# A graph layer and a mixture of experts in one kernel: own orders for the opening and the end, identity products on TensorE, float32 downs for the last group, routing of the first and last group on VectorE, the bias in one product

**Profile.** How to read it: one execution, slowest core, us unless ns; L and a number is a source line. 1 busy time by engine, 2 the same in 40 slices (tenths; PEclk the granted TensorE clock), 3 DMA queues, 4 the chain that set the end, 5 groups by cost and what they waited for, 6 DMA issues and landing times.

```text
span 355.6 us, 6774 instructions
## 1 busy us (share of the span) xinstructions
PE 327.0 (92%) x1715; PEld 272.7 (77%) x1715; DVE 296.0 (83%) x961; ACT 246.2 (69%) x480; POOL 190.1 (53%) x285
## 2 busy tenths in 40 slices
PE   0859879999999999999999999999999999998785
PEld 0738668887888878888878888888888788886653
DVE  2546778979997999989898989999998989999483
ACT  1263747878685977879686869687797868676471
POOL 4433726375763838284665748384737567324300
PEclk9995969999999999999999999999999999999699
DMA  6520370918254462818162654628191726152541
GB/s 189 148 89 3 78 248 6 307 48 269 89 163 168 135 224 64 293 31 293 60 231 95 179 177 137 219 78 277 31 301 56 257 85 219 41 183 86 145 147 32
DMA packets 38363, 52.30 MB, mean 147 GB/s; under 512 B 2386, under 2 KB 30148, under 8 KB 38340
## 3 DMA queue, kind: packets, MB, share of 16 engines
q1 hardware_dynamic: 38016, 51.83, 45.6%
q10 hardware_dynamic: 324, 0.21, 0.3%
HBM read 47.57 MB, written 4.46 MB: 146 GB/s over the span
## 4 chain that ended last, share of the span: by engine, by line
PE 39%; POOL 22%; issue 16%; DVE 9%; DMA 8%; ACT 3%; SPq 1%; POOLq 0%; DVEq 0%; ACTq 0%
PE bankY L931 11%; PE bankH L931 9%; DMA adj_sb<-in_adj 8%; PE bankB L931 8%; PE bankA L931 7%; POOL rs L429 4%; POOL adj_sb L297 3%; POOL rs L411 3%; POOL xb L420 3%; DVE gc L825 2%; POOL c_parts L474 2%; POOL ve L427 2%; PE bankT L945 2%; PE bankA L988 2%; DVE z L767 1%
## 5 line engine op out<-in xcount | busy, mean ns | idle before, releaser
L833 DVE TENSOR_TENSOR gc_lo<-gc,gc_hi 128x512 fp32r<-128x512 f32 x128 | 86.4, 689 | 19.3 <-ACT gc_hi L609 19.2
L599 ACT ACTIVATE g_sb<-bankH,mb1T 128x512 f32<-128x512 f32 x128 | 87.2, 682 | 16.8 <-PE bankH L931 15.4
L825 DVE TENSOR_TENSOR gc<-g_sb,c_bc 128x512 f32<-128x512 f32 x128 | 88.4, 704 | 2.7 <-DMA c_bc<-c_row 2.7
L609 ACT ACTIVATE gc_hi<-gc 128x512 fp32r<-128x512 f32 x128 | 75.3, 625 | 3.3 <-DVE gc L825 2.4
L297 POOL TENSOR_TENSOR adj_sb<-adj_sb,diag 128x256 f32<-128x256 f32 x30 | 25.4, 867 | 82.8 <-DMA adj_sb<-in_adj 79.8
L931 PE MATMUL bankH<-zT_hi,w_lo 128*128 128x512 f32 x128 | 57.6, 450 | 0.4 <-ACT g_sb L599 0.4
L931 PE MATMUL bankY<-gc_hi,w_lo 128*128 128x512 f32 x128 | 52.8, 413 | 1.9 <-DVE gc_lo L833 1.0
L931 PE MATMUL bankH<-zT_lo,w_hi 128*128 128x512 f32 x128 | 51.4, 401 | 0.0
L931 PE MATMUL bankH<-zT_hi,w_hi 128*128 128x512 f32 x128 | 51.1, 400 | 0.0
L931 PE MATMUL bankY<-gc_lo,w_hi 128*128 128x512 f32 x128 | 50.9, 398 | 0.0
L931 PE MATMUL bankY<-gc_hi,w_hi 128*128 128x512 f32 x128 | 50.8, 397 | 0.0
(11 more groups left out here) (131 smaller groups left out, 648.2 us busy)
## 6 DMA issues: line engine op xcount, KB each, us to landing
c_bc<-c_row SPq DMA_DIRECT2D x64, 512.0 KB, 5.9
adj_sb<-in_adj SPq DMA_DIRECT2D x16, 512.0 KB, 7.6
x_sb<-in_x SPq DMA_DIRECT2D x16, 256.0 KB, 6.6
out<-o_sb SPq DMA_DIRECT2D x16, 256.0 KB, 2.3
w_sb<-in_L_ffn_w SPq DMA_DIRECT2D x2, 512.0 KB, 8.0
c_row<-c_whole SPq DMA_DIRECT2D x16, 16.0 KB, 1.4
mb_sb<-in_L_ffn_b SPq DMA_DIRECT2D x12, 4.0 KB
W_sb<-in_L_gnn_W ACTq DMA_DIRECT2D x1, 128.0 KB, 4.7
```

What stands on the lines that cost most here:

```text
L599: nc.scalar.activation(g_sb[:, e, :], bankH[e % 2][:], ACT.Gelu, bias=mb1T[:, e:e + 1]).then_inc(g_ready, 1)
L609: nc.scalar.activation(gc_hi[:, e % DEPTH, :], gc[:, e % DEPTH, :], ACT.Copy).then_inc(hi_ready, 1)
L825: nc.vector.tensor_tensor(gc[:, e % DEPTH, :], g_sb[:, e, :], c_bc[:, i.parity, e, :], ALU.mult).then_inc(gc_ready, 1)
L833: nc.vector.tensor_tensor(gc_lo[:, e % DEPTH, :], gc[:, e % DEPTH, :], gc_hi[:, e % DEPTH, :].bitcast(F32), ALU.subtract).then_inc(lo_read ...
```

**Starting point.**

- Median of 3 runs: 355.48 us (354.16 to 358.41)
- Profiled execution: 357.44 us, span 355.6 us
- TensorE (PE) busy: 327.0 us, 92% of the span
- VectorE (DVE) busy: 296.0 us, 83%
- ScalarE (ACT) busy: 246.2 us, 69%
- GpSimd (POOL) busy: 190.1 us, 53%
- Mean granted TensorE clock: 0.964 of full speed

**Reference program.**

```python
# x: 32 x 256 x 128, adj: 32 x 256 x 256
def layernorm(x): ...            # over the last axis, no scale
def gnn(x, adj, eps, W1, b1, W2, b2):
    h = (1.0 + eps) * x + einsum('bnm,bmd->bnd', adj, x)
    return relu(h @ W1 + b1) @ W2 + b2            # 128 -> 256 -> 128
def moe(tokens):                                  # 8 experts, top 2
    probs = softmax(tokens @ router_w.T)
    rw, re = top_k(probs, 2)
    rw = rw / max(rw.sum(-1), 1e-12)
    combine = zeros(N, 8); combine[n, re[n]] = rw[n]
    out = tokens
    for e in range(8):
        h = gelu(tokens @ w1[e] + b1[e])          # exact gelu, 128 -> 128
        out = out + combine[:, e:e+1] * (h @ w2[e] + b2[e])
    return out
x = x + gnn(layernorm(x), adj, ...)
x = x + moe(layernorm(x))
```

**Patch.** The opening (two iterations) and the end (two iterations and the drain) are taken out of the shared lists on every engine and written out step by step; the loop's lists are reordered too. The bias goes as one product of 512 columns: the three parts of the transposed weights are copied by a transfer into 24 lines (`c_lines`), zeros fill the rest. TensorE gets ten `keep_busy` products of the identity in the opening. For groups 0 and 15 the combine weights are computed by VectorE. The downs of group 15 are plain float32 products straight into the output's layout, so `high`, `low`, the copy of the result and the output transposes fall away for it. The lists of GpSimd, ScalarE, VectorE and the transfers are reordered in the same way as TensorE's, of which the core is shown.

```diff
+            def write_lines(i):
...
+                sp.wait_ge(cT_ready, i.count(1, 1))
...
+                after(sp, bias_done, i.count(1, 0))
+                sp.dma_start(c_lines[0:LINES, :].bitcast(F32), cT[:].bitcast(F32)).then_inc(lines_in, 16)
...
-            sp.dma_start(x_sb[:, 0], rows(first, x_rows)).then_inc(x_in[0], 16)
+            sp.dma_start(adj_sb[:, 0], rows(group[0], adj_rows)).then_inc(adj_in[0], 16)
             sp.dma_start(eps1[:], eps.partition_broadcast(P)).then_inc(eps_landed, 16)
-            sp.dma_start(adj_sb[:, 0], rows(first, adj_rows)).then_inc(adj_in[0], 16)
...
+            sp.dma_start(x_sb[:, 1], rows(group[1], x_rows)).then_inc(x_in[1], 16)
+            sp.wait_ge(adj_in[0], 16)
+            sp.dma_start(adj_sb[:, 1], rows(group[1], adj_rows)).then_inc(adj_in[1], 16)
...
+            def combine_weights(n):
...
+                step(1, nc.vector.scalar_tensor_tensor(tilt[:], first_e[:], -0.5, wide(th[:]), ALU.add, ALU.mult))
...
+                step(2, nc.vector.scalar_tensor_tensor(c_parts[:, WHOLE].rearrange("p e t -> p t e"), tilt[:], 0.5,
+                                                       chosen[:], ALU.add, ALU.mult))
...
+                step(3, nc.vector.tensor_copy(both.bitcast(F32R), whole.unsqueeze(1).to_broadcast([P, 2, PART])))
...
+            def last_output(m):
+
+                dve.wait_ge(down_done, m.count(E, E))
+                dve.wait_ge(bias_done, m.count(1, 1))
...
+                nc.vector.tensor_tensor(o_sb[:], bankY[:].rearrange("p (t d) -> p t d", t=T), res[:, m.parity],
+                                        ALU.add).then_inc(o_ready, 1)
...
-                pe.wait_ge(cT_ready, i.count(1, 1))
+                pe.wait_ge(lines_in, i.count(16, 16))
                 if i.k is None and i.c == 0:
                     pe.wait_ge(mb2_split, 2)
+                mm(bankY[:], mb2[:], c_lines[:], False, False).then_inc(bias_done, 1)
+
+            def last_down(i, e):
+
+                pe.wait_ge(gc_ready, i.count(E, e + 1))
+                if e == 0:
+                    pe.wait_ge(yT_ready, i.count(1, 0))
+                    mm(bankY[:], zeros[:], zT_hi[:, i.parity], True, False)
                 for t in range(T):
-                    mm(bankY[:, t * P:(t + 1) * P], mb2[:, t, :], cT[:], False, False)
+                    done = mm(bankY[:, t * D:(t + 1) * D], gc[:, e % DEPTH, t * P:(t + 1) * P], w2_sb[:, e, :],
+                              False, e == E - 1 and t == T - 1)
+                done.then_inc(down_done, 1)
...
+            def keep_busy(bank):
+
+                mm(bank[:], ident[:], ident[:].unsqueeze(1).to_broadcast([P, T, P]), True, True)
+
             pe.wait_ge(pool_const, 2)
+            keep_busy(bankH[1])
+            keep_busy(bankH[1])
...
+            keep_busy(bankH[1])
+            adj_transposes(group[0], 0)
+            adj_transposes(group[0], 1)
+            keep_busy(bankH[1])
+            aggregate(group[0])
+            keep_busy(bankH[1])
+            adj_transposes(group[1], 0)
+            adj_transposes(group[1], 1)
             pe.wait_ge(setup_dve, SETUPS)
...
+            ffn1(group[0], 0)
+            ffn1(group[0], 1)
             pe.wait_ge(W2_landed, 16)
...
+            ffn2(group[0])
+            keep_busy(bankH[1])
+            aggregate(group[1])
+            adj_transposes(group[2], 0)
+            keep_busy(bankH[1])
+            adj_transposes(group[2], 1)
+            keep_busy(bankH[1])
+            z_transposes(group[0])
+            ffn1(group[1], 0)
+            ffn1(group[1], 1)
+            router(group[0])
+            up(group[0], 0)
+            up(group[0], 1)
+            ffn2(group[1])
+            up(group[0], 2)
+            weight_transpose(group[0])
...
             def iteration(i):
                 a, b, n, f = i.at(-2), i.at(-1), i.at(1), i.at(2)
...
+                router(i)
+                aggregate(n)
+                output_transposes(a)
+                down(b, 0)
                 up(i, 0)
                 up(i, 1)
-                down(b, 0)
-                output_transposes(a)
-                bias(b)
-                adj_transposes(f, 0)
...
             run(pe, iteration)
...
+            router(group[15])
+            up(group[15], 0)
+            up(group[15], 1)
+            output_transposes(group[13])
+            down(group[14], 0)
+            up(group[15], 2)
+            up(group[15], 3)
+            bias(group[14])
+            up(group[15], 4)
+            weight_transpose(group[15])
+            down(group[14], 1)
+            up(group[15], 5)
+            down(group[14], 2)
+            down(group[14], 3)
...
+            last_down(group[15], 5)
+            last_bias(group[15])
+            last_down(group[15], 6)
+            last_down(group[15], 7)
```

More of the change, by code:

```diff
@@ L272, in run, with last @@
                 iteration(Step(k, 5))
-            for c in range(GROUPS - 4, GROUPS + 2):
+            for c in range(GROUPS - 4, GROUPS - 2):
                 iteration(Step(None, c))
+        group = [Step(None, c) for c in range(GROUPS)]
         def opened(s, groups):
             return s.k is None and s.c < groups
+        def last(s):
+            return s.k is None and s.c == GROUPS - 1
         def absent(s):
@@ L360, in _ @@
             sp.dma_start(w2_sb[:], w2.rearrange("e f d -> f e d")).then_inc(w2_landed, 16)
[L361 to L367, removed]
+            load(group[2], rows(group[2], x_rows), rows(group[2], adj_rows))
+            load(group[3], rows(group[3], x_rows), rows(group[3], adj_rows))
+            write_row(group[0])
+            read_rows(group[0], 0)
+            read_rows(group[0], 1)
+            read_rows(group[0], 2)
+            write_lines(group[0])
+            read_rows(group[0], 3)
+            write_row(group[1])
+            read_rows(group[1], 0)
             def iteration(i):
@@ L390, in _ @@
             run(sp, iteration)
+            read_rows(group[13], 1)
+            read_rows(group[13], 2)
+            read_rows(group[13], 3)
+            store(group[12], rows(group[12], out_rows))
+            write_row(group[14])
+            write_lines(group[13])
+            read_rows(group[14], 0)
+            read_rows(group[14], 1)
+            read_rows(group[14], 2)
+            write_lines(group[14])
+            read_rows(group[14], 3)
+            write_row(group[15])
+            read_rows(group[15], 0)
+            read_rows(group[15], 1)
+            store(group[13], rows(group[13], out_rows))
+            write_lines(group[15])
+            read_rows(group[15], 2)
+            read_rows(group[15], 3)
+            store(group[14], rows(group[14], out_rows))
+            store(group[15], rows(group[15], out_rows))
             sp.wait_ge(o_stored, 16 * GROUPS)
@@ L494, in _ @@
             assert const.n == DIAG
[L495 to L499, removed]
-            pool.wait_ge(b2_landed, 16)
[L501 to L504, removed]
+            ln1_rstd(group[0])
+            pool.wait_ge(b2_landed, 16)
+            add_bias(group[0])
+            pool.wait_ge(self_added, NC)
+            add_self(nc.gpsimd, pool, group[1])
+            ln1_rstd(group[1])
+            add_self(nc.gpsimd, pool, group[2])
+            add_bias(group[1])
+            ln2_rstd(group[0])
+            residual(group[0])
+            add_self(nc.gpsimd, pool, group[3])
+            ln1_rstd(group[2])
+            add_bias(group[2])
+            ln2_rstd(group[1])
+            gap_first(group[1])
+            combine_weights(group[1])
             def iteration(i):
@@ L508, in iteration @@
                 residual(b)
[L509 to L513, removed]
+                ln1_rstd(n)
+                add_bias(n)
+                ln2_rstd(i)
+                gap_first(i)
                 add_self(nc.gpsimd, pool, f)
-                gap_first(i)
                 combine_weights(i)
             run(pool, iteration)
+            residual(group[13])
+            ln1_rstd(group[15])
+            add_bias(group[15])
+            ln2_rstd(group[14])
+            gap_first(group[14])
+            combine_weights(group[14])
+            residual(group[14])
+            ln2_rstd(group[15])
+            residual(group[15])
         @block.scalar
@@ L636, in _ @@
[L636 to L640, removed]
+            adjT_copy(group[0], 0)
+            adjT_copy(group[0], 1)
+            aT_copy(group[0])
+            adjT_copy(group[1], 0)
+            adjT_copy(group[1], 1)
+            act.wait_ge(setup_dve, SETUPS)
+            hidden_relu(group[0], 0)
+            hidden_relu(group[0], 1)
+            normalise(group[1])
             act.wait_ge(w1_landed, 16)
@@ L642, in _ @@
             nc.scalar.activation(w1_hi[:], w1_sb[:], ACT.Copy).then_inc(w_high, 1)
-            z_high(first)
-            hidden_relu(second, 0)
-            hidden_relu(second, 1)
             act.wait_ge(w2_landed, 16)
```

(223 more changed lines are left out.)

264 lines of the change are left out of this document (161 added, 103 removed).

**Predicted.** The prediction took TensorE to bound the middle, with gains mainly where it waits or runs at a lower clock, in the opening and at the end. 355.5 - 6 - 2.4 - 5 = 342 us, between 335 and 350.

**After the run.** Run time went down by 4.0%.

The changed kernel takes 338.69 us (median; 338.15 to 338.93), the kernel before 354.82 us beside it: a ratio of 0.9598, with a 95% interval from 0.9525 to 0.9672. The profiled executions are 336.4 and 355.6 us long, 19.2 us apart; the median gain is 16.1 us, since the profiled execution of before, at 357.44 us, was a long one.

The account below looks back on a forecast made before the run.

Parts of the forecast that it names:

- The opening: From 20 to 50 us: about half of 12.5 us lost by TensorE comes back, 6 us.
- both mechanisms named: Opening: identity products fill waits so the clock may stay at 2.4 GHz, and the first routing leaves GpSimd; 6 us with interleaving.
- the hope that the clock stays up: Opening: identity products fill TensorE's waits so that the clock may stay at 2.4 GHz; part of the 6 us.
- The middle: TensorE, busy nearly all the time, can gain little; one bias product for four saves 0.15 us in 16 groups, 2.4 us.
- The end: From 330 us on: 6 of 11.1 us back by VectorE routing and dropped steps, about 1 us lost to float32 downs; 5 us.
- The counter case: Loop's new order: TensorE waits 1.2 us more per group for ScalarE or VectorE; 19 us lost, 361 us; slower: chance 0.05.
- The three terms: Forecast gains over the whole kernel: opening 6 us, bias 2.4 us in 16 groups, end 5 us.

**Why the prediction was right.**

The forecast was 342 us with a range from 335 to 350 us; the changed kernel takes 338.69 us against 354.82 us. The profiled executions differ by 19.2 us, of which 6.4 us come from the opening, 5.9 us from the middle and 7.0 us from the end. The gain has no single cause; the largest single one shown is the last group's float32 downs, which need no splits, with 4.2 to 5.2 us. The new order of the loop's lists gives 3.0 to 3.8 us, and moving the first routing off GpSimd 3.8 us between medians, of which 2.6 us lie between the routers of groups 0 and 1 in the profiled executions. Identity products that run in TensorE's waits in the opening gave 4.5 us on the one chip where the kernel ran with and without them. The float32 downs and the moved routing have one kind of cause: steps that GpSimd or VectorE had to do ahead of what TensorE needed next no longer hold it up. For the loop's order this is shown for 0.9 to 1.7 us only.

- **The opening, forecast 6 us: 6.4 us, by both mechanisms named, but the closeness is partly luck.** The forecast took half of what TensorE lost from 20 to 50 us, for identity products in the waits and for the routing off GpSimd. Between executions of the changed kernel and of four variants that leave the opening alone, this opening took 62.5 to 65.2 us; the 6.4 us go by the shortest. Identity products in the waits: without them the kernel took 342.79 us beside 338.34 us with them. The first aggregation took 2.36 us with and 3.78 us without them, although the granted-clock column read 1.00 in both; the engine had worked on identity products before it in the one case and waited 2.41 us in the other. The Trainium skill says in "TensorE: Matmul & The Clock Gate", section "What's actually happening", that the throttled state is the default and that activity releases it; the trace agrees, where with the products one identity product took 1.92 us at 10.78 us and one took 1.02 us at 14.68 us. The routing off GpSimd: with the first routing put back there the kernel took 342.12 us, 3.8 us more, because GpSimd's second norm of group 1 stood behind it, its last step started 2.5 us later, and TensorE waited 2.53 us for that group's normalised values in place of 0.36 us. The two figures add up to more than 6.4 us. Each holds 1.3 to 1.5 us from the stretch between the routers of groups 1 and 2, which took 20.3 us in the changed kernel and 21.6 to 21.8 us in the two variants, but 21.8 to 21.9 us also in the four variants that left the opening alone. What failed is the hope that the clock stays up. TensorE's wait of 2.6 us at the router of group 1 is still there, and the granted clock was 0.57 in the four microseconds from 44 us on. In three of the four variants with the opening unchanged it also fell before, to 0.86 from 8 to 20 us, with all identity products in place.
- **The middle, forecast 2.4 us for the bias and otherwise "little": mis-sized, 5.9 us.** The forecast said that TensorE bounds the middle because it is busy nearly all the time. The step that failed was reading that busy share as little to gain. From 80 to 120 us it was busy 39.65 of 40 us before the change, and still a group took 19.5 us on the average against 19.06 us after. With the old order of all four engines' loop lists the twelve groups took 232.5 us in place of 228.7 us: the new order is worth 3.0 to 3.8 us. With GpSimd's list alone put back they took 230.4 us, so 0.9 to 1.7 us of that are GpSimd's: it used to wait 59.6 us in ten groups for the adjacency's transfers with the routing queued behind. The rest is shared by the other three lists and was not taken apart. TensorE's weight loads waited 4.2 us for VectorE's normalised values in those ten groups before the change, 3.9 us with all four lists back, and not at all in the changed kernel. With GpSimd's list alone back they waited 1.9 us for its combine weights instead, and not for those values. So the wait for VectorE's values points to the rest's cause without proving it. With the old lists the middle is still 2.0 us shorter than the 234.5 us before the change, which is about what the bias's 0.15 us in twelve groups, 1.8 us, would give; the bias alone was not put back.
- **The end, forecast 5 us: too small, 7.0 us, and with the wrong weights inside.** The forecast counted float32 downs as about 1 us lost on TensorE and set the vanished splits against it. With the last group's downs split again the end took 50.4 us, where ends with the float32 downs took 45.2 to 46.3 us: they give 4.2 to 5.2 us, most of the end, since eight splits on VectorE, the copy and the transposes no longer stand in the chain. The loss on TensorE was of the size forecast: six float32 downs ran from 325.13 to 330.40 us, 0.88 us each, where three fp32r products take 0.70 us. The routing was priced by one GpSimd step of 3.16 us; in the same trace the median of that step's sixteen executions was 0.64 us. Put back on GpSimd, the last routing left the end at 45.9 us in its profiled execution. Its median was 342.20 us, without a changed kernel on the same chip, so its price stays open.
- **The counter case**, TensorE waiting 1.2 us more in every group in the new loop, did not come: in the changed kernel the groups follow each other every 19.06 us.

The three terms added up to 13.4 us against a measured 16.1 us between medians. In the profiled executions, 19.2 us apart, the middle was forecast 3.5 us and the end 2.0 us too small.

**What to carry to other kernels.**

A list that an engine works in order should not hold a wait for a transfer ahead of a step that another engine needs soon; look for it in the waits of the engine that idles most and in those of TensorE's weight loads, even when the busiest engine shows almost no idle time. For the last tile of a pipeline the scheme that is cheapest in the steady state may be wrong: there a longer product that needs fewer steps on other engines ends earlier. A step's price is its median in the trace, not the one execution that the chain happened to show. Products that only keep TensorE busy help where they last as long as the wait that they are to fill; their worth is judged from several executions, since one opening can run in more than one way.

**What the runs showed of the hardware that was not expected.**

- The granted-clock column reads 1.00 from the start, while the first eight transposes take 1.92 us and the next eight, with tiles of the same shape, 1.04 us. The column tells of a fall, not of the slow start; durations of equal products tell both.
- The start differs between executions of one opening. With the last downs split, a change at the other end, the first eight transposes took 1.04 us at 8.07 us; TensorE then waited 2.32 us for the normalised input, the aggregation took 3.62 us, and the granted clock from 8 to 20 us was 0.86. That opening took 65.2 us, the 62.5 us one ran slow transposes, had no such wait, and aggregated in 2.23 us. The opening that was fast early ended later.
- A GpSimd step on 128x64 values (the high parts of the weights) took between 0.29 and 2.04 us, 0.62 us in the median, within the run that had the first routing on GpSimd; VectorE makes the same parts with a cast in 0.195 us. The step behind it, a subtraction on 128x32 values, is the same instruction on both: 0.25 to 0.58 us on GpSimd, 0.58 us in the median, and 0.19 us on VectorE. The Trainium skill, "GPSIMD Engine Reference", section "4.1 Engine selection", calls GpSimd about twice as slow for elementwise work of two inputs; here the subtraction is three times as slow at the median.
